# One front stage in place of setup and node stage, softmax copies shared by DVE and POOL, accumulators cleared in pieces by the POOL

## What was changed

Setup and node stage become one block, `front_phase`. x is loaded in four parts; the first 14 windows get their statistics and both norms first, and the projections begin. The rest of the setup work is cut into pieces that DVE does after taking window 0, 1, 2 and so on. Gain and bias move from DVE to ACT. The setup's small transfers move from the queue of SP to that of the POOL. TensorE transposes the edge rows between the last ten projections. The gathered rows lie in the scores' memory, and two of the intermediate tables are dropped. In the softmax stage DVE makes the copies 0, 2, 4 and 6 of 13 before its first scan. In the gather stage the POOL clears the accumulators in 8 pieces, one after preparing each of the first 8 groups, in place of one memset on DVE.

```diff
+def front_phase(nc, g, a):
+    FIRST = 14
+    PARTS = ((0, 7), (7, FIRST), (FIRST, 34), (34, WINDOWS))
+    COUNT_TRIP = 12
+    TURN_FROM = 40
...
         @block.sync
         def _(sp):
+            load_x(0)
+            load_x(1)
...
+            sp.dma_start(wqkv[:], a.wqkv.rearrange("(c p) n -> p c n", p=P)).then_inc(w_in, 16)
...
+            load_x(2)
+            load_x(3)
             sp.dma_start(last_i[:], bcast(a.last_dst, [P, EDGE_TILES])).then_inc(loaded, 16)
+            with sp.Fori(0, WINDOWS // 2) as i:
+                for u in range(2):
+                    w = i * 2 + u
+                    sp.wait_ge(qkv_taken, w + 3)
+                    sp.dma_start(kv_w[bass.ds(w, 1), :, :]..., kv[:, u, :]).then_inc(kv_out[u], 16)
...
         @block.vector
+            stats_of(*PARTS[0])
+            stats_of(*PARTS[1])
+            variance_of(early)
+            first_norm(early, 1)
+            second_norm(early, 2)
+            dve.wait_ge(w_in, 80)
...
+            for w in range(WINDOWS):
+                take(w)
+                if w < 4:
+                    stats_of(FIRST + 5 * w, FIRST + 5 * w + 5)
+                elif w < 8:
+                    stats_of(18 + 4 * w, 22 + 4 * w)
+                elif w == 8:
+                    variance_of(late)
+                elif w == 9:
+                    first_norm(late, 3)
+                elif w == 10:
+                    second_norm(late, 4)
+                elif w == 11:
+                    exits()
+                elif 12 <= w < 12 + SCOLS:
+                    tiles_below(w - 12)
+                elif w == 19:
+                    tiles_and_windows()
+                elif w == 20:
+                    steps_of_windows(0, 4)
+                elif w == 21:
+                    steps_of_windows(4, SCOLS)
+                elif w == 26:
+                    groups_of_windows()
...
+                elif w == 32:
+                    places_of_edges(0, 4)
...
+                elif TURN_FROM <= w < TURN_FROM + SCOLS:
+                    take_turned(w - TURN_FROM)
         @block.scalar
+            def gain(w, u):
+                act.wait_ge(xn_turned, w + 3)
+                act.wait_ge(qkv_ready, w + 1)
+                for c in range(KC):
+                    last = nc.scalar.activation(xT[:, u, c, :], tp[u][:, c * P:(c + 1) * P], ACT.Identity,
+                                                bias=b1[:, c:c + 1], scale=g1[:, c:c + 1])
+                last.then_inc(xT_ready, 1)
...
         @block.tensor
+            trips(COUNT_TRIP, TURN_FROM // 2)
+            for w in range(TURN_FROM, WINDOWS):
+                if w + 1 < WINDOWS:
+                    turn(w + 1, (w + 1) % 2)
+                project(w, w % 2)
+                if w < TURN_FROM + SCOLS:
+                    turn_edges(w - TURN_FROM)
...
 def softmax_phase(nc, g, a):
+        BY_DVE = (0, 2, 4, 6)
...
             for b in range(BATCHES):
-                nc.gpsimd.tensor_copy(in_turn[:, 4 * b:4 * b + 4, :, :], by_chunk[:, 4 * b:4 * b + 4, :, :]).then_inc(ordered, 1)
+                if b not in BY_DVE:
+                    nc.gpsimd.tensor_copy(in_turn[:, 4 * b:4 * b + 4, :, :], by_chunk[:, 4 * b:4 * b + 4, :, :]).then_inc(ordered, 1)
...
+            for b in BY_DVE:
+                nc.vector.tensor_copy(in_turn[:, 4 * b:4 * b + 4, :, :], by_chunk[:, 4 * b:4 * b + 4, :, :]).then_inc(ordered_dve, 1)
...
 def gather_phase(nc, g, a):
+    CLEAR = (TABLE_WINDOWS + RING - 1) // RING
...
+            for j in range(RING):
+                prepare(j, j)
+                nc.gpsimd.memset(g.acc[:, j * CLEAR:min((j + 1) * CLEAR, TABLE_WINDOWS), :], 0.0).then_inc(cleared, 1)
...
+                    if first_lap:
+                        dve.wait_ge(cleared, r // CLEAR + 2)
                     add(j, r, wins[r % 4])
-            nc.vector.memset(g.acc[:], 0.0).then_inc(cleared, 1)
             dve.sem_inc(added, RING)
-            dve.wait_ge(cleared, 2)
             for j in range(LEAD):
                 pick(j, j)
                 weigh(0, j, j)
-            with dve.Fori(0, LAPS - 1) as i:
+            lap(0, False, True)
+            dve.wait_ge(cleared, RING + 1)
+            with dve.Fori(1, LAPS - 1) as i:
                 lap(i, False)
```

More of the change, by code:

```diff
@@ L266, in scales @@
                                    ALU.mult, ALU.mult).then_inc(mv_ready, 1)
-def node_phase(nc, g, a):
-    HALF = WINDOWS // 2
+def front_phase(nc, g, a):
[3 more added lines that the diff above has]
+    TURN_FROM = 40
     with ExitStack() as ctx:
         t = Tools(nc, ctx)
+        SPAN = SCOLS * P
+        places = g.scores[:, 0:STEPS, :].rearrange("p s h -> p (s h)")
+        ends_g = places[:, 0:2 * SPAN].bitcast(i32).rearrange("p (c e) -> p c e", c=SCOLS)
+        ew_g, srcf_g, key_g = (places[:, (2 + n) * SPAN:(3 + n) * SPAN].rearrange("p (c e) -> p c e", c=SCOLS)
+                               for n in range(3))
+        exit_step, below = (places[:, 5 * SPAN + n * EDGE_TILES:5 * SPAN + (n + 1) * EDGE_TILES] for n in range(2))
+        dst_g, src_g = ends_g[:, :, 0:P], ends_g[:, :, P:2 * P]
+        last_i, iota_tile = t.sb("last_i", [P, EDGE_TILES], i32), t.sb("iota_tile", [P, EDGE_TILES])
+        iota_p, iota_step = t.sb("iota_p", [P, 1]), t.sb("iota_step", [P, SCOLS])
+        tile_f, win_f, win_base = t.sb("tile_f", [P, SCOLS]), t.sb("win_f", [P, SCOLS]), t.sb("win_base", [P, SCOLS])
+        tile_i, win_i = t.sb("tile_i", [P, SCOLS], i32), t.sb("win_i", [P, SCOLS], i32)
+        relb_g = t.sb("relb_g", [P, SCOLS, P], bf16)
+        windows = t.sb("windows", [P, 8, TABLE_WINDOWS])
+        windows_i = t.sb("windows_i", [P, TABLE_WINDOWS], i32)
+        counts, last_group, offset, total = (windows[:, n, :] for n in range(4))
+        scratch, each, ones_w = windows[:, 4, :], windows[:, 5, :], windows[:, 6, :]
+        ones_p = t.sb("ones_p", [P, P])
+        no_rows = t.sb("no_rows", [P, 2, D])
+        of_group, base_f = t.sb("of_group", [P, GCOLS]), t.sb("base_f", [P, GCOLS])
+        of_group_i, base_i = t.sb("of_group_i", [P, GCOLS], i32), t.sb("base_i", [P, GCOLS], i32)
         xs, st = g.xs, g.st
@@ L293, in node_phase, with load_x @@
         kv_w = a.kv_d.rearrange("(w p) d -> w p d", p=P)
+        x_w = a.x.rearrange("(w p) d -> p w d", p=P)
         @block.sync
         def _(sp):
+            def load_x(n):
+                part = slice(*PARTS[n])
+                sp.dma_start(xs[:, part, :], x_w[:, part, :]).then_inc(x_in[n], 16)
+            load_x(0)
+            load_x(1)
             with nc.allow_non_contiguous_dma(reason="two short vectors"):
@@ L302, in _ @@
             sp.dma_start(be[:], bcast(a.be, [P, DH])).then_inc(w_in, 16)
-            with sp.Fori(0, HALF) as i:
+            load_x(2)
+            load_x(3)
+            sp.dma_start(last_i[:], bcast(a.last_dst, [P, EDGE_TILES])).then_inc(loaded, 16)
+            with sp.Fori(0, WINDOWS // 2) as i:
                 for u in range(2):
@@ new lines, in _ @@
+            nc.gpsimd.iota(iota_tile[:], [[1, EDGE_TILES]], base=0, channel_multiplier=0,
+                           allow_small_or_imprecise_dtypes=True).then_inc(consts, 1)
+            nc.gpsimd.iota(iota_step[:], [[P, SCOLS]], base=0, channel_multiplier=1,
+                           allow_small_or_imprecise_dtypes=True).then_inc(consts, 1)
+            nc.gpsimd.memset(g.ones[:], 1.0).then_inc(consts, 1)
+            nc.gpsimd.memset(ones_p[:], 1.0).then_inc(consts, 1)
+            nc.gpsimd.memset(ones_w, 1.0).then_inc(consts, 1)
@@ new lines, in _ @@
+            nc.gpsimd.memset(no_rows[:], 0.0).then_inc(consts, 1)
+            nc.gpsimd.memset(g.win_row[0:1, 0:LEAD], 0).then_inc(consts, 1)
+            nc.gpsimd.memset(g.q[:, WINDOWS:, :], 0.0).then_inc(consts, 1)
+            pool.wait_ge(consts, 10)
+            pool.dma_start(a.v_d.rearrange("(p n) d -> p n d", p=P)[:, STEPS:STEPS + 2, :], no_rows[:]).then_inc(rows_out, 16)
+            pool.wait_ge(tiles_known, 1)
+            for c in range(SCOLS):
+                for into, rows in ((ends_g, a.ends_rows), (ew_g, a.ew_rows)):
+                    nc.gpsimd.indirect_dma_start(
+                        out=into[:, c, :], out_offset=None, in_=rows,
+                        in_offset=bass.IndirectOffsetOnAxis(ap=tile_i[:, c:c + 1], axis=0)).then_inc(gathered, 16)
@@ new lines, in _ @@
+            with nc.allow_non_contiguous_dma(reason="two rows of 896 numbers"):
+                pool.dma_start(a.steps_d[0:1, :].rearrange("o (c p) -> p (o c)", p=P), tile_i[:]).then_inc(rows_out, 16)
+                pool.dma_start(a.steps_d[1:2, :].rearrange("o (c p) -> p (o c)", p=P), win_i[:]).then_inc(rows_out, 16)
+            pool.wait_ge(rows_out, 48)
+            pool.dma_start(g.tile_row[:], a.steps_d[0:1, :]).then_inc(rows_in, 16)
+            pool.dma_start(g.win_row[0:1, LEAD:], a.steps_d[1:2, :]).then_inc(rows_in, 16)
@@ new lines, in _ @@
+            pool.wait_ge(grouped, 1)
```

(231 more changed lines are left out.)

268 lines of the change are left out of this document (59 added, 209 removed).

## The program it belongs to

```python
x0 = layernorm(x)                             # the first norm
xn = layernorm(x0) * ln1_g + ln1_b            # the second norm
q, k, v = xn @ Wq + bq, xn @ Wk + bk, xn @ Wv + bv   # 8 heads of 32
ep = edge_attr @ We + be
scores = einsum('ehd,ehd->eh', q[dst], k[src] + ep) * 32 ** -0.5 * ew[:, None]
ex = exp(scores - segment_max(scores, dst)[dst])
attn = ex / segment_sum(ex, dst)[dst]
out = segment_sum(attn[:, :, None] * v[src], dst) @ Wo + bo
# then a dense layer, and for each node 2 of 8 experts
```

## The kernel as it stood

| | before |
|---|---|
| median of 3 runs | 2804.79 us (2804.07 to 2807.49) |
| the profiled execution, its time and its span | 2809.2 us, span 2807.4 us |
| mean granted TensorE clock | 0.886 |
| busy: PE, DVE, ACT, POOL | 2320.0, 1798.2, 1123.0, 1410.9 us |
| DMA | 576.36 MB, mean 205 GB/s |
| setup stage | 0 to 59.7 us |
| node stage | 59.7 to about 212 us |
| score stage | about 214 to 1275.8 us |
| softmax stage, gather stage begins | 1275.8 us, about 1365 us |

### Its profile

The page is one execution under the profiler, slowest core; times in us unless marked ns, Lnnn a source line. Parts: engine busy times, 40 slices in busy tenths (PEclk is TensorE's granted clock), DMA queues, the critical chain, the costliest instruction groups (busy, mean ns, idle before and its releaser), DMA issues. The chain is left out here.

```text
span 2807.4 us, 47067 instructions
## 1 busy us (share of the span) xinstructions
PE 2320.0 (83%) x9899; PEld 1825.9 (65%) x9900; DVE 1798.2 (64%) x2968; ACT 1123.0 (40%) x2375; POOL 1410.9 (50%) x1634
## 2 busy tenths in 40 slices
PE   1997777777777778772599999989999975999998
PEld 0555555545555455551388888867888865888887
DVE  7566777777677777777899999973444447222222
ACT  0213322323222222221588888753545430333332
POOL 2006777777777777772255555440000001677776
PEclk9998777788778887776699999999999987999999
DMA  6228999999999999990599999735111110344444
GB/s 145 87 95 289 339 337 343 337 338 340 338 338 336 339 340 338 342 337 27 163 294 295 293 296 295 255 94 175 52 49 52 49 43 16 60 71 71 71 71 60
DMA packets 449490, 576.36 MB, mean 205 GB/s; under 512 B 47634, under 2 KB 382820, under 8 KB 449334
## 3 DMA queue, kind: packets, MB, share of 16 engines
q0 software_dynamic: 90928, 258.36, 30.8%
q1 hardware_dynamic: 248440, 208.62, 23.7%
q10 hardware_dynamic: 110094, 109.07, 11.1%
HBM read 425.17 MB, written 150.71 MB: 205 GB/s over the span
## 5 line engine op out<-in xcount | busy, mean ns | idle before, releaser
L556 POOL DMA_INDIRECT x_or_keys<-kv_table,k_stage x832 | 790.0, 949 | 259.5 <-issue 226.3
L707 PE MATMUL q_ps<-r,onehotT 128*128 x1664 | 572.5, 504 | 102.7 <-ACT onehotT L636 101.2
L707 PEld LDWEIGHTS q_ps<-r,onehotT 128*128 128x128 f32 x1664 | 399.0, 252 | 188.7 <-issue 120.3
L1013 PE MATMUL sum_ps<-x_or_keys 128*128 128x264 f32 x1984 | 444.2, 388 | 20.3 <-DVE x_or_keys L966 20.3
L1013 PEld LDWEIGHTS sum_ps<-x_or_keys 128*128 128x128 f32 x1984 | 378.6, 191 | 85.7 <-DVE x_or_keys L966 20.5
L575 DVE TENSOR_TENSOR x_or_keys<-x_or_keys,ep_ps 128x1024 f32<-128x1024 f32 x208 | 253.4, 1218 | 243.6 <-DMA x_or_keys<-kv_table,k_stage 237.1
L642 ACT COPY k_stage<-src 128x4 int32 x204 | 39.4, 193 | 710.0 <-DVE x_or_keys L575 702.7
L966 DVE TENSOR_TENSOR x_or_keys<-x_or_keys 128x1024 f32<-128x1024 f32 x248 | 301.2, 1215 | 2.9 <-DMA x_or_keys<-v_by_step 2.9
L582 DVE TENSOR_TENSOR x_or_keys<-x_or_keys,q_ps 128x1024 f32<-128x1024 f32 x208 | 252.6, 1214 | 52.5 <-PE q_ps L707 52.1
L691 PE MATMUL ep_ps<-we,ef 128*128 128x64 f32 x832 | 158.3, 321 | 146.3 <-DVE x_or_keys L575 138.2
L933 ACT ACTIVATE far_v<-iota_row,place_v 128x128 bf16<-128x128 f32 x744 | 242.5, 388 | 60.6 <-POOL place_v L953 40.9
(11 more groups left out here) (271 smaller groups left out, 3103.7 us busy)
## 6 DMA issues: line engine op xcount, KB each, us to landing
x_or_keys<-v_by_step SPq DMA_DIRECT2D x248, 512.0 KB, 4.8
v_by_step<-x_or_keys ACTq DMA_DIRECT2D x208, 512.0 KB
ef<-in_ef_t SPq DMA_DIRECT2D x832, 32.0 KB
x_or_keys<-kv_table,k_stage POOLq DMA_INDIRECT x832
kv_table<-x_or_keys SPq DMA_DIRECT2D x50, 256.0 KB, 2.0
expert_w<-in_E POOLq DMA_DIRECT2D x2, 4096.0 KB, 22.9
x_or_keys<-in_x SPq DMA_DIRECT2D x1, 6400.0 KB, 27.3
xs_o<-in_x SPq DMA_DIRECT2D x25, 256.0 KB, 2.7
```

The source lines that it names most:

```text
L556: nc.gpsimd.indirect_dma_start(out=k[:, p, s, :], out_offset=None, in_=a.kv_d, in_offset=bass.IndirectOffsetOnAxis(ap=stage[:, p, s:s + 1] ...
L707: last = nc.tensor.matmul(q_ps[p % 2][:, s * D:(s + 1) * D], onehotT[:, p % 2, s, :], g.q[:, bass.ds(win, 1), :].rearrange("p o d -> p (o ...
L1013: last = nc.tensor.matmul(sum_ps[r][:, 0:ACC], onehot[:, r, s, :], v[:, r, s, :], start=(s == 0), stop=(s == UNIT - 1))
```

## On the chip

Change in run time: -1.3%.

The changed kernel takes 2768.64 us (median of 4 runs, 2767.18 to 2770.28), the kernel before 2805.09 us beside it: a ratio of 0.9869, with a 95% interval from 0.9852 to 0.9886. It is faster by 36.4 us.

A forecast was written before the change was run, and what follows sets the result against it. TensorE was taken to set the node stage's pace, busy 142.86 of 152.30 us. 2804.8 - 43 (front, net) - 4 (softmax) - 1 (gather) = 2757 us; predicted 2758 us, between 2744 and 2774.

The forecast's parts named there:

- What the front wins at its start: Setup and node stage: first projection at 20 us in place of 68.72, a gain of 48.7 us.
- DVE's setup work hides between the takes: Node stage: DVE has 1.7 us free a window, 85 us in all, so nearly all 44.58 us of setup work should hide.
- The transposes of edge rows: Merged front: 21 transposes of edge rows give back about 3 us of TensorE.
- What the stores of K and V cost: Merged front: about 3 us given back, in which the first K/V stores queue behind the rest of x.
- Softmax: Softmax stage: scans wait less for the POOL's copies, DVE spends about 2.4 us on its own; about 4 us saved.
- Gather: Gather stage: the 11.28 us memset goes, but the load awaited by the first weighing starts no sooner; 0 to 1 us saved.
- strongest way to the other side: Front: DVE's setup pieces don't hide, 44.58 us and the transposes come back, about 2806 us; slower was given 0.02.

## Looking back

### Why the prediction was right in its range and 10.6 us too low

The change made the kernel 36.4 us faster (2805.09 to 2768.64 us); 47 us were forecast, with a range from 2744 to 2774 us that holds the result. Nearly all of the gain comes of the merged front: with setup and node stage put back and the rest of the change kept, the kernel was only 4.8 us faster than before.

- **What the front wins at its start: right.** The first projection was put at 20 us in place of 68.72; it came at 18.14 us, because only 14 windows of x, their statistics and norms and the weights stand ahead of it. That is 50.6 us, where 48.7 were forecast.
- **DVE's setup work hides between the takes: right.** From 18.14 to 102.28 us TensorE is busy 84.14 of 84.14 us, at 2.80 us a window after the first, and no projection in the whole front waits for the sake of a piece of DVE's setup work.
- **The transposes of edge rows: right.** Forecast 3 us; the seven windows that have them take 3.13 us in place of 2.80, which makes 2.3 us.
- **What the stores of K and V cost: the step that failed.** The prediction gave back about 3 us, for the first stores queueing behind the rest of x. That cost nothing: no such wait shows before 102 us. The stores were held up later, by the setup's own small tables: five tables of the steps and groups of edges, 2560 numbers, each a piece of 4 bytes because a column is stored as a row. Before, they went out in the setup stage, with no K/V store to hold up. Merged, they run beside the stores of K and V, which DVE waits for before it can use their buffer again: 6.68 and 5.21 + 0.62 us. After each of the two gaps TensorE runs at the lower of its two clock levels for a window (granted clock 0.51, where the stretches without gaps show 1.00; 1.2 in place of 2.4 GHz), which takes 5.5 to 5.6 us in place of 2.8. In all 14.45 us. With the five tables transposed on TensorE and stored as rows of 512 bytes, no such wait was left and the kernel was 13.9 us faster than the changed one; with the step tables alone stored so, 6.2 us faster, and only the second wait was left; with the step tables stored once more, 5.9 us slower, and a third wait of 9.09 us was there. The trace of the kernel before had the sign: these tables took 7.2 to 13.9 us to land, and a store of 256 KB right behind them took 9.1 us, where K/V stores with nothing in their way take 2.0. The prediction counted only who waits for such transfers, not what they hold up. The 14.45 us are those of one profiled execution; in others with the same front the first gap was 3.3 to 3.8 us, not 5.0.
- **Softmax: right in mechanism, large by 1.2 us.** Forecast 4 us. Four copies by DVE took 2.68 us and took away 5.8 us of waiting: 8.19 us before the four scans became 2.35 us. The stage is 2.8 us shorter in the changed kernel's trace, and 1.9 us with the old front.
- **Gather: right.** Forecast 0 to 1 us. The 11.28 us memset went, and a wait of 13.85 us for V stands in its place; the stage takes 463.72 us in place of 463.76. The first load of V is issued 12.7 us after the stage's start, behind eleven loads of weights, one of which takes 6.27 us to issue. With eight loads of V issued ahead of the weights, the ninth was waited for instead (8.68 us), and the kernel took the same time whether the POOL or DVE cleared (2763.31 and 2763.25 us). So with the loads in their old order taking the clearing off DVE gained nothing because the first load of V came late; with V first, DVE began 9.9 us sooner without the clearing and lost nearly all of it at the ninth load, which stood behind the weights. What the clearing costs when no load is late wasn't measured.

So 47 us of forecast less 10.6 us: 11.5 us more than forecast for stores (14.45 against 3), 1.2 us for the softmax stage and up to 1 us for the gather stage, against 1.9 us at the start and 0.7 us at the transposes; that makes 11.1 us; the rest lies within the spread of the runs.

The prediction's strongest way to the other side was that DVE's setup pieces would each wait for ACT, the POOL's gathers or a store, and the 44.58 us would come back. No piece did. What waited for a store was the step that hands K over, which the prediction had in no term but the 3 us, and it cost about a third of those 44.58 us. That the forecast lay within its range all the same owes something to chance: nothing in its sum stood for these waits.

### What to carry to other kernels

When two stages are merged, list not only the work that moves and who waits for it, but every transfer that moves and who else has transfers in flight then: five tables, 10 KB in all, in pieces of 4 bytes cost 14 us here, while the 44.58 us of DVE work that were to be hidden cost TensorE no gap behind the first projection. A table that must be turned from a column into a row was cheaper turned on TensorE first (a transpose of 0.27 us and a DVE copy of 0.27 us) and stored in rows. Where clearing or another piece of work is taken from an engine, look what it waits for next: here DVE would wait for a load until 2.5 us after its clearing ended, so taking the clearing away gained nothing.

### What the runs showed of the hardware

- A store of 3.5 KB in 896 pieces of 4 bytes took 10.3 us to land, in 7 rows of 512 bytes 2.3 us, by the same queue. The time doesn't go by the number of pieces: tables of 256 pieces took 9.5 to 12.7 us, three of them in flight together. A page of the Trainium skill, "DMA: Bandwidth & Descriptors", section Specifications, gives 512 bytes as the smallest transfer for full rate and says that smaller ones become read-modify-write; the landing times agree in direction, and no run here shows the mechanism.
- Such a store on one queue stops a large one on another: K/V stores of 256 KB landed in 2.0 us at their best and in 11.5 us at their worst beside the small pieces, and for 4.4 us no bytes moved at all. The same page of the Trainium skill, section "Queues, rings and completion order", says that an engine takes turns between its queues by whole packets, of at most 64 descriptors. The trace has each table of 3.5 KB as 16 packets of 224 bytes, 56 pieces each, so a whole small table could go as one turn of each engine, which would fit. Turns alone don't explain it: K/V packets that had already begun took up to 5.13 us in place of 0.08. What they stand still for stays open.
- Gaps of 5.00 and 3.63 us in TensorE's work were each followed by a window at the lower clock level, which took 2.7 us more: of the 14.45 us lost in the front 8.6 are gaps and about 5.5 the two slow windows.
